# Two products behind each other in every third slot of the second attention

## The chip, the cores and the metric

The kernel runs on one core of a Trainium2 chip. The metric is the time of one execution on the device in microseconds (us). Before the change it is 2932.01 us, the median of three runs (2931.88 to 2933.84).

## The reference, cut to what matters

The input x is 2 x 2048 x 256 in float32. Four residual blocks follow one another: a first attention over 2048 keys, a feed-forward block that ends in a count of spikes, a second attention, and the same feed-forward block again.

```python
x = x + attn_a(layernorm(x))
x = x + ffn(layernorm(x))
x = x + attn_b(layernorm(x))      # the change is here
x = x + ffn(layernorm(x))

def attn_b(x):                    # H = 16 heads, dh = 16, t = 256
    q = (x @ Wq + bq).reshape(b, h, dh, t)      # b = 2, t = 2048 rows laid
    k = (x @ Wk + bk).reshape(b, h, dh, t)      # as (h, dh, t) by a plain reshape
    v = (x @ Wv + bv).reshape(b, h, dh, t)
    attn = softmax(einsum('bhdt,bhds->bhts', k, v) * temperature)
    return einsum('bhdt,bhts->bhds', q, attn).reshape(b, t, d)
```

The second attention weighs the score rows (k times v), takes a softmax along each row, and multiplies q with the weights. That last multiplication is what the kernel calls a product.

## The kernel before, in words

The 4096 rows of x are 32 tiles of 128. A first stage runs the first attention, the first feed-forward block and the projections of the second attention. A second stage (`phase_b` of each engine) runs the second attention of tile i beside the second feed-forward block of an earlier tile. Every engine has its own program, and the programs meet at semaphores.

A tile of the second stage has 32 slots, two for each of its 16 heads, since the 2048 columns of a head's scores are taken in two pieces of 1024. In slot c three engines hand one piece on:

- TensorE (PE) computes the scores: two matmuls of 128x512 into one of three PSUM buffers (`head_scores`, L662). It waits until the buffer's former piece has been read by the exponential, by the semaphore `exp_b`. The order of the three buffers makes that the piece of three slots earlier; only in slot 8 it is that of two slots earlier, and in slot 9 that of four.
- VectorE (DVE) takes the negative maximum of each row of the piece (`head_maxima`, L908).
- ScalarE (ACT) takes the exponential with that maximum as its bias, writes it to the SBUF tile `big`, and sums it (`head_exp`, L1090).

Between the score pieces TensorE has other work, and its place is written out in tables of slots. `UP_B` and `DOWN_B` place the matmuls of the feed-forward block (L617, L628) in slots 4 to 21. `PROD_AT` places the 16 products of a tile (`product`, L642). A product is one head: four fp32 matmuls of 32 columns each, `qw` times 512 columns of `big`, into the four quarters of the PSUM bank `bank_g`. The trace has two records for each, so eight for a product. The first eight heads of a tile are multiplied in slots 22 and on of the tile's own pass (the second list of `PROD_AT`); an entry of 32 means slot 0 of the next pass. The last eight heads are multiplied in slots 6 to 16 of the next pass (the first list). Within a slot the order is: scores, feed-forward, products.

After the last product of a tile ScalarE copies `bank_g` to SBUF (`keep_product`, L1078), one slot behind the last entry of the first list; a DMA then lays it out for the feed-forward block. GpSimd (POOL) weighs q with the row sums (`qw`, L1290) before each half of eight products, and does the spikes and the squares of the feed-forward block.

In the rest of this document "score c" is the start of the two score matmuls of slot c, "maximum c" and "exponential c" the starts of the instructions on the same piece.

Of the kernel before, what the change touches and what calls it, by code (L numbers as in the profile page):

```python
# [53 lines left out]
CPT = H * NCH  # L54
NBUF = 3
HALF = H // 2
# [15 lines left out]
DOWN_A, DOWN_B = [26, 26, 27, 27, 28, 29, 30, 30], [17, 18, 18, 19, 19, 20, 20, 21]  # L72


PROD_AT = [6, 7, 9, 10, 12, 13, 15, 16], [22, 23, 25, 26, 28, 29, 31, 32]


def spike_count(value):
# [26 lines left out]
def build(nc, x, w_in, b_in_col, b_in_row, w_out, b_out, wq, bq_col, wkv, bkv_row, temp, w_fc, w_proj, out):  # L105
# [9 lines left out]
    with ctx:  # L115
# [154 lines left out]
        def need(eng, s, value):  # L270

            if not (isinstance(value, int) and value <= 0):
                eng.wait_ge(s, value)  # L273
# [10 lines left out]
        def tile_at(it, lag):  # L284

            if isinstance(it, int) and not 0 <= it - lag < T:
                return None
            return it - lag
# [228 lines left out]
        def _(pe):  # L517
# [85 lines left out]
            def ffn_transpose(n):  # L603
                pe.wait_ge(ffn_xn, n + 1)
                need(pe, ffn_ysb, n)
                if isinstance(n, int) and n == T:
                    pe.wait_ge(qkv_qf, T)
                transpose2(bank_f, xn).then_inc(ffn_tr, 1)

            def ffn_up(n, f):  # L610

                if f == 0:
                    pe.wait_ge(ffn_xT, n + 1)
                if f == 4:
                    pe.wait_ge(ffn_relu, 2 * n + 1)
                for k in range(KC):
                    last = mm(bank_f[:, (f % 4) * P:(f % 4 + 1) * P], w_fc_sb[:, k, f * P:(f + 1) * P], xnT[:, k, :],  # L617
                              start=(k == 0), stop=(k == KC - 1))
                if f % 4 == 3:
                    last.then_inc(ffn_fc, 1)  # L620

            def ffn_down(n, f):

                if f == 0:
                    pe.wait_ge(ffn_relu, 2 * n + 2)
                if f % 4 == 0:
                    pe.wait_ge(ffn_sq, 2 * n + f // 4 + 1)
                last = mm(bank_f[:, 0:D], hid[:, f * P:(f + 1) * P], w_proj_sb[:, f, :], start=(f == 0), stop=(f == FF // P - 1))  # L628
                if f == FF // P - 1:
                    last.then_inc(ffn_y, 1)  # L630


            def product(i, half, n):

                if n == 0:
                    pe.wait_ge(w_qw, 2 * i + half + 1)
                    if half == 0:
                        need(pe, prod_kept, i)
                        if isinstance(i, int) and i == 0:
                            pe.wait_ge(qkv_qf, T - 2)  # L640
                for sc in range(SC):
                    last = mm(bank_g[32 * sc:32 * sc + 32, :], qw[:, sc * BANK // CH, n, :],  # L642
                              expo[:, HALF * half + n, sc * BANK:(sc + 1) * BANK],
                              start=(half == 0 and n == 0), stop=(half == 1 and n == HALF - 1))
                last.then_inc(prod_done, 1)

            def head_scores(i, par, c):

                if c == 0:
                    if isinstance(i, int):  # L650
                        pe.wait_ge(b_loaded[par], 16 * 17 * (i // 2 + 1))
                    else:
                        pe.wait_ge(b_loaded[par], 8 * 17 * (i - par) + 16 * 17)
                buf, ago = buffers_b[CPT * par + c]
                if isinstance(i, int) and i == 0 and c < ago:
                    last = max(q for q in range(2 * CPT) if buffers_a[q][0] == buf)
                    pe.wait_ge(exp_a, CPT * (T - 2) + last + 1)
                need(pe, exp_b, CPT * i + c - ago + 1)
                row = c // NCH * P
                for k in range(CH // BANK):  # L660
                    col = (c % NCH) * CH + k * BANK
                    last = mm(score[buf][:, k * BANK:(k + 1) * BANK], bstack[:, par, 0, row:row + P],  # L662
                              bstack[:, par, 1, col:col + BANK], start=True, stop=True)
                last.then_inc(scores_b, 1)

            def head_product(i, c):

                for n, at_c in enumerate(PROD_AT[1]):
                    if c == (min(at_c, CPT - 1) if isinstance(i, int) and i == 0 else at_c):
                        product(i, 0, n)  # L670


            def phase_a(it, par, b):
# [12 lines left out]
                for c in range(CPT):  # L686
# [67 lines left out]
                    if head0(it):  # L754
                        head_product(0, c)
# [3 lines left out]
            def phase_b(it, par, _):  # L759
                i, i1, i2 = tile_at(it, 0), tile_at(it, 1), tile_at(it, 2)  # L760
                for c in range(CPT):
                    if i is not None:
                        head_scores(i, par, c)
                    if i2 is not None:
                        if c == 1:
                            ffn_transpose(T + i2)
                        for f in range(FF // P):
                            if c == UP_B[f]:
                                ffn_up(T + i2, f)
                        for f in range(FF // P):  # L770
                            if c == DOWN_B[f]:
                                ffn_down(T + i2, f)
                    if i1 is not None and c + CPT in PROD_AT[1] and not (isinstance(i1, int) and i1 == 0):
                        product(i1, 0, PROD_AT[1].index(c + CPT))
                    if i1 is not None and c in PROD_AT[0]:
                        product(i1, 1, PROD_AT[0].index(c))
                    if i is not None:
                        head_product(i, c)
            iterations(pe, phase_b, first=1)


# [203 lines left out]
        def _(act):  # L985
# [85 lines left out]
            def keep_product(i):  # L1071

                act.wait_ge(prod_done, H * (i + 1))
                need(act, attn_loaded, 16 * 2 * SC * i)
                if isinstance(i, int) and i == 0:
                    act.wait_ge(att_opt, T)
                    act.wait_ge(ffn_x1, T)
                a.activation(prod, bank_g[:, :], ACT.Copy).then_inc(prod_kept, 1)  # L1078

            def head_exp(i, par, c):  # L1080

                if c == 0:
                    need(act, w_sum, 2 * 2 * (i - 1))
                    if isinstance(i, int) and i == 0:
                        act.wait_ge(att_sum, 2 * (T - 1))
                    need(act, prod_done, H * (i - 1) + HALF)
                if c == CPT // 2:
                    need(act, prod_done, H * i)
                act.wait_ge(max_b, CPT * i + c + 1)
                a.activation(expo[:, c // NCH, (c % NCH) * CH:(c % NCH + 1) * CH], score[buffers_b[CPT * par + c][0]][:, :],  # L1090
                             ACT.Exp, bias=nmax[:, par, c // NCH, c % NCH:c % NCH + 1],
                             accum_out=esum[:, par, c // NCH, c % NCH:c % NCH + 1]).then_inc(exp_b, 1)
                if c == 15:
                    row_fac(i, 0)
                if c == 31:
                    row_fac(i, 1)
# [59 lines left out]
            def phase_b(it, par, _):  # L1156
                i, i1, i2 = tile_at(it, 0), tile_at(it, 1), tile_at(it, 2)
                for c in range(CPT):
                    if i is not None:
                        head_exp(i, par, c)  # L1160
                    if i1 is not None and c == PROD_AT[0][-1] + 1:
                        keep_product(i1)
# [294 lines left out]
```

## Time and profile before

| | |
|---|---|
| median of 3 runs | 2932.01 us |
| profiled execution | 2935.42 us, span 2933.6 us |
| PE busy | 2423.0 us (83%) |
| DVE busy | 2521.4 us (86%) |
| ACT busy | 2553.6 us (87%) |
| POOL busy | 1294.2 us (44%) |
| mean granted TensorE clock | 0.959 |
| products (L642), records | 4096, 546.2 us busy |

The second stage begins near 1472 us. Its first maximum starts at 1473.6 us and its last ends at 2888.7 us. In between, 31 tiles follow each other at 42.0 to 43.3 us each. The trace holds all 2048 score matmuls, 1024 maxima and 1024 exponentials of it.

### The profile page before, as it was taken

How to read it: one execution, taken by the hardware profiler on the slowest of the kernel's cores; microseconds unless marked ns; L12 is line 12 of the kernel's file. 1: busy time of each engine (PE TensorE's matmuls, PEld its weight loads, DVE VectorE, ACT ScalarE, POOL GpSimd, SP SyncE). 2: the span in 40 equal slices, each digit the busy share in tenths (PEclk: the TensorE clock that was granted, in tenths of full speed). 3: DMA queues.
4: the chain of work that ended last, by engine and by line, in shares of the span. 5: the costliest groups of instructions: out<-in, count | busy, mean ns of one | idle time of the engine just before them, and what ended most of it. 6: DMA issues, size and time to landing. Idle time of an engine off the chain costs nothing. (4 is left out here: it accounts for less than half of the span.)

```text
span 2933.6 us, 46648 instructions
## 1 busy us (share of the span) xinstructions
PE 2423.0 (83%) x12672; PEld 1062.4 (36%) x12672; DVE 2521.4 (86%) x2596; ACT 2553.6 (87%) x4753; POOL 1294.2 (44%) x1912
## 2 busy tenths in 40 slices
PE   5578777777777777777776999999999999999997
PEld 2234444334433343333431333333333333333333
DVE  4588888999999999999955999989988998999894
ACT  2499889999999999999955999999999999999994
POOL 1136665455544555545541344334434433443444
PEclk9799999999999999999977999999999999999999
DMA  8511221221211111111001111111111111101100
GB/s 202 150 47 49 54 66 55 69 68 47 62 33 39 39 30 37 32 39 39 28 23 49 42 40 32 38 40 39 29 43 39 33 35 40 42 26 42 39 27 13
DMA packets 197198, 139.15 MB, mean 47 GB/s; under 512 B 92419, under 2 KB 186117, under 8 KB 197126
## 3 DMA queue, kind: packets, MB, share of 16 engines
q1 hardware_dynamic: 197126, 138.28, 17.4%
q8 instruction: 33, 0.54, 0.1%
q14 instruction: 39, 0.32, 0.0%
HBM read 92.04 MB, written 41.94 MB: 46 GB/s over the span
## 5 line engine op out<-in xcount | busy, mean ns | idle before, releaser
L908 DVE TENSOR_REDUCE nmax<-score 128x1 f32<-128x1024 f32 x1024 | 1213.8, 1216 | 174.7 <-PE score L662 157.9
L926 DVE TENSOR_REDUCE nmax<-score 128x1 f32<-128x1024 f32 x1024 | 1197.9, 1213 | 121.0 <-PE score L692 113.8
L1090 ACT ACTIVATE big<-score,nmax 128x1024 f32<-128x1024 f32 x1024 | 1138.5, 1119 | 132.9 <-DVE nmax L908 126.5
L1110 ACT ACTIVATE score<-score,nmax 128x1024 f32<-128x1024 f32 x1024 | 1118.5, 1098 | 38.0 <-DVE nmax L926 35.5
L692 PE MATMUL score<-big,shared 128*128 128x512 bf16 x2048 | 634.8, 396 | 273.4 <-ACT score L1110 264.3
L662 PE MATMUL score<-shared 128*128 128x512 bf16 x2048 | 621.4, 391 | 109.5 <-ACT big L1090 81.5
L642 PE MATMUL bank_g<-big,qw 128*32 128x512 f32 x4096 | 546.2, 606 | 2.3 <-POOL qw L1290 1.3
L662 PEld LDWEIGHTS score<-shared 128*128 128x128 bf16 x2048 | 138.8, 98 | 657.2 <-ACT big L1090 523.0
L1232 POOL TENSOR_TENSOR hid<-hid 128x512 f32<-128x512 f32 x128 | 133.0, 1039 | 515.4 <-ACT hid L1056 515.4
L692 PEld LDWEIGHTS score<-big,shared 128*128 128x128 bf16 x2048 | 136.5, 99 | 564.9 <-ACT score L1110 511.8
L617 PEld LDWEIGHTS bank_f<-xnT,w_fc_sb 128*128 128x128 f32 x2048 | 300.3, 200 | 79.0 <-ACT hid L1056 24.4
L617 PE MATMUL bank_f<-xnT,w_fc_sb 128*128 128x128 f32 x2048 | 312.9, 286 | 10.2 <-ACT hid L1056 8.3
L1248 POOL TENSOR_SCALAR spk<-y 128x256 f32<-128x256 f32 x248 | 266.3, 1074 | 24.9 <-POOL cnt L1250 14.9
L628 PE MATMUL bank_f<-w_proj_sb,hid 128*128 128x256 f32 x1024 | 275.4, 382 | 2.1 <-POOL hid L1232 1.0
L1110 ACT ACTIVATION_READ_ACCUMULATOR score<-score,nmax 128x1 f32 x1024 | 219.4, 214 | 0.0
L628 PEld LDWEIGHTS bank_f<-w_proj_sb,hid 128*128 128x128 f32 x1024 | 191.9, 190 | 69.0 <-ACT hid L1056 17.6
L1090 ACT ACTIVATION_READ_ACCUMULATOR big<-score,nmax 128x1 f32 x1024 | 207.9, 203 | 0.0
L1250 POOL TENSOR_TENSOR cnt<-cnt,spk 128x256 f32<-128x256 f32 x248 | 179.8, 725 | 23.3
L642 PEld LDWEIGHTS bank_g<-big,qw 128*32 128x32 f32 x4096 | 81.4, 108 | 219.5 <-issue 217.4
L1056 ACT ACTIVATE hid<-bank_f 128x512 f32<-128x512 f32 x128 | 76.9, 601 | 36.7 <-PE bank_f L617 35.2
L1222 POOL TENSOR_SCALAR var<-mv 128x1 f32<-128x1 f32 x96 | 22.7, 236 | 191.7 <-DVE mv L955 98.4
L1383 POOL TENSOR_TENSOR xin<-x_in,pieces 128x256 f32<-128x256 f32 x32 | 23.4, 731 | 178.6 <-DMA pieces<-shared 143.6
(134 smaller groups left out, 1652.9 us busy)
## 6 DMA issues: line engine op xcount, KB each, us to landing
shared<-q_parts SPq DMA_DIRECT2D x256, 64.0 KB, 2.4
shared<-kb_parts SPq DMA_DIRECT2D x256, 64.0 KB, 2.2
shared<-vb_parts SPq DMA_DIRECT2D x256, 64.0 KB, 2.2
big<-k_parts SPq DMA_DIRECT2D x32, 256.0 KB, 6.5
big<-k_parts SPq DMA_DIRECT2D x64, 128.0 KB, 3.0
kb_parts<-shared SPq DMA_DIRECT2D x96, 64.0 KB, 1.6
vb_parts<-shared SPq DMA_DIRECT2D x96, 64.0 KB, 1.6
shared<-in_x SPq DMA_DIRECT2D x32, 128.0 KB, 2.4
```

What stands on the lines that cost most here:

```text
L617: last = mm(bank_f[:, (f % 4) * P:(f % 4 + 1) * P], w_fc_sb[:, k, f * P:(f + 1) * P], xnT[:, k, :], start=(k == 0), stop=(k == KC - 1))
L628: last = mm(bank_f[:, 0:D], hid[:, f * P:(f + 1) * P], w_proj_sb[:, f, :], start=(f == 0), stop=(f == FF // P - 1))
L642: last = mm(bank_g[32 * sc:32 * sc + 32, :], qw[:, sc * BANK // CH, n, :], expo[:, HALF * half + n, sc * BANK:(sc + 1) * BANK], start=(hal ...
L662: last = mm(score[buf][:, k * BANK:(k + 1) * BANK], bstack[:, par, 0, row:row + P], bstack[:, par, 1, col:col + BANK], start=True, stop=True)
L692: last = mm(score[buf][:, k * BANK:(k + 1) * BANK], qstack[:, par, c // NCH, :], keys[:, b, c // NCH, col:col + BANK], start=True, stop=True)
L908: v.tensor_reduce(nmax[:, par, c // NCH, c % NCH:c % NCH + 1], score[buffers_b[CPT * par + c][0]][:, :], AX.X, ALU.max, negate=True).then_ ...
L926: v.tensor_reduce(nmax[:, par, c // NCH, c % NCH:c % NCH + 1], score[buffers_a[CPT * par + c][0]][:, :], AX.X, ALU.max, negate=True).then_ ...
L1090: a.activation(expo[:, c // NCH, (c % NCH) * CH:(c % NCH + 1) * CH], score[buffers_b[CPT * par + c][0]][:, :], ACT.Exp, bias=nmax[:, par, ...
L1110: a.activation(s[:, :], s[:, :], ACT.Exp, bias=nmax[:, par, c // NCH, c % NCH:c % NCH + 1], accum_out=esum[:, par, c // NCH, c % NCH:c % N ...
L1232: g_.tensor_tensor(h, h, h, ALU.mult).then_inc(ffn_sq, 1)
L1248: ins = g_.tensor_scalar(spk[:, :], y_n, LEVELS[k // 2], 0.0, ALU.is_gt, ALU.add)
L1250: ins = g_.tensor_tensor(cnt[:, :], cnt[:, :], spk[:, :], ALU.add)
```

## The change

The entries of `PROD_AT` come in equal pairs, three slots apart. `head_product` no longer has a special case for the first tile, and the special case for an entry of 32 goes, since no entry is above 31. The loop in `phase_b` of TensorE is written so that two entries of one slot are both issued.

```diff
-PROD_AT = [6, 7, 9, 10, 12, 13, 15, 16], [22, 23, 25, 26, 28, 29, 31, 32]
+PROD_AT = [6, 6, 9, 9, 12, 12, 15, 15], [22, 22, 25, 25, 28, 28, 31, 31]
...
-                    if c == (min(at_c, CPT - 1) if isinstance(i, int) and i == 0 else at_c):
+                    if c == at_c:
                         product(i, 0, n)
...
-                    if i1 is not None and c + CPT in PROD_AT[1] and not (isinstance(i1, int) and i1 == 0):
-                        product(i1, 0, PROD_AT[1].index(c + CPT))
-                    if i1 is not None and c in PROD_AT[0]:
-                        product(i1, 1, PROD_AT[0].index(c))
+                    for n in range(HALF):
+                        if i1 is not None and c == PROD_AT[0][n]:
+                            product(i1, 1, n)
```

Line numbers from L777 on are one lower in the changed kernel (the exponential is L1089, the maximum L907); L642 and L662 stay.

On TensorE, slots 21 to 25 of a tile (`bank_f` is the bank of the feed-forward block, L628 its second matmul), before:

```order
L628 MATMUL bank_f<-w_proj_sb,hid 128x256
L662 MATMUL score<-shared 128x512 x2
L642 MATMUL bank_g<-big,qw 32x512 x4
L662 MATMUL score<-shared 128x512 x2
L642 MATMUL bank_g<-big,qw 32x512 x4
L662 MATMUL score<-shared 128x512 x4
```

The same place now:

```order
L628 MATMUL bank_f<-w_proj_sb,hid 128x256
L662 MATMUL score<-shared 128x512 x2
L642 MATMUL bank_g<-big,qw 32x512 x8
L662 MATMUL score<-shared 128x512 x6
L642 MATMUL bank_g<-big,qw 32x512 x8
```

The second product has moved from behind score 23 to behind score 22, and three score pieces (23, 24 and 25) now stand in a row before the next pair.

On TensorE, slots 5 to 9, where the feed-forward block's first matmuls (L617) stand too, before:

```order
L617 MATMUL bank_f<-xnT,w_fc_sb 128x128 x4
L662 MATMUL score<-shared 128x512 x2
L642 MATMUL bank_g<-big,qw 32x512 x4
L662 MATMUL score<-shared 128x512 x2
L642 MATMUL bank_g<-big,qw 32x512 x4
L662 MATMUL score<-shared 128x512 x2
L617 MATMUL bank_f<-xnT,w_fc_sb 128x128 x2
L662 MATMUL score<-shared 128x512 x2
```

And now:

```order
L617 MATMUL bank_f<-xnT,w_fc_sb 128x128 x4
L662 MATMUL score<-shared 128x512 x2
L642 MATMUL bank_g<-big,qw 32x512 x8
L662 MATMUL score<-shared 128x512 x4
L617 MATMUL bank_f<-xnT,w_fc_sb 128x128 x2
L662 MATMUL score<-shared 128x512 x2
```

Score 7 now waits for both products of slot 6; score 8 and its feed-forward matmuls follow score 7 at once.

On ScalarE, slots 14 to 21 (L1069 is the factor of the row sums, L1061 the copy that ends the feed-forward matmuls), before:

```order
L1090 ACTIVATE big,esum<-score,nmax 128x1024 x2
L1069 ACTIVATE fac<-dlt 128x16
L1090 ACTIVATE big,esum<-score,nmax 128x1024 x2
L1078 ACTIVATE shared<-bank_g 128x512
L1090 ACTIVATE big,esum<-score,nmax 128x1024 x3
```

And now:

```order
L1089 ACTIVATE big,esum<-score,nmax 128x1024 x2
L1068 ACTIVATE fac<-dlt 128x16
L1089 ACTIVATE big,esum<-score,nmax 128x1024
L1077 ACTIVATE shared<-bank_g 128x512
L1089 ACTIVATE big,esum<-score,nmax 128x1024 x4
```

The copy of the finished products stands behind exponential 16 in place of exponential 17.

## Rows read from the trace of the kernel before

**Rows 1.** Busy time by stage: stretch, length, busy of PE, PEld, DVE, ACT, POOL, clock, DMA.

```profile
400.00:1390.00 990.00, 761.41 (x3413) 394.15 (x3411) 915.15 (x937) 942.63 (x1802) 514.24 (x705) 0.97 0.17 45
...
1600.00:2000.00 400.00, 374.88 (x2275) 132.78 (x2276) 363.63 (x360) 367.29 (x668) 161.36 (x269) 1.00 0.13 36
```

**Rows 2.** Groups by line, 1600 to 2600 us: busy, mean ns | idle before, by releaser.

```profile
L908 DVE TENSOR_REDUCE nmax<-score 128x1 f32<-128x1024 f32 x753 | 892.5, 1215 | 86.9 <-PE score L662 74.3 <-POOL dlt L1269 4.0
L1090 ACT ACTIVATE big<-score,nmax 128x1024 f32<-128x1024 f32 x753 | 837.3, 1119 | 76.5 <-DVE nmax L908 71.8
L662 PE MATMUL score<-shared 128*128 128x512 bf16 x1506 | 450.4, 385 | 59.5 <-ACT big L1090 58.2
```

**Rows 3.** Timeline of PE, tile 12 slot 22 on: start, length, engine, line [idle <-releaser].

```profile
2064.91 0.60 PE L662 MATMUL score<-shared 128*128 128x512 bf16 x2
2065.45 1.07 PE L642 MATMUL bank_g<-big,qw 128*32 128x512 f32 x8
2066.45 0.61 PE L662 MATMUL score<-shared 128*128 128x512 bf16 x2
...
2067.98 1.10 PE L662 MATMUL score<-shared 128*128 128x512 bf16 x4
...
2070.01 0.60 PE L662 MATMUL score<-shared 128*128 128x512 bf16 x2
...
2072.60 0.61 PE L662 MATMUL score<-shared 128*128 128x512 bf16 x2 [0.45 <-ACT big L1090]
...
2075.67 1.04 PE L662 MATMUL score<-shared 128*128 128x512 bf16 x4
...
2082.59 0.60 PE L662 MATMUL score<-shared 128*128 128x512 bf16 x2 [0.53 <-ACT big L1090]
```

**Rows 4.** Timeline of DVE in the same stretch.

```profile
2068.62 1.23 DVE L908 TENSOR_REDUCE nmax<-score 128x1 f32<-128x1024 f32 x1 [0.31 <-PE score L662]
2069.77 0.42 DVE L863 BATCH_NORM_STATS2 st<-xin 128x6 f32<-128x256 f32 x1
2070.10 1.21 DVE L908 TENSOR_REDUCE nmax<-score 128x1 f32<-128x1024 f32 x1
...
2076.31 2.36 DVE L908 TENSOR_REDUCE nmax<-score 128x1 f32<-128x1024 f32 x2 [0.31 <-PE score L662]
```

**Rows 5.** Timeline of ACT in the same stretch, and the copy L1078 ahead of it.

```profile
2062.08 0.59 ACT L1078 ACTIVATE shared<-bank_g 128x512 f32<-128x512 f32 x1
2062.56 1.12 ACT L1090 ACTIVATE big<-score,nmax 128x1024 f32<-128x1024 f32 x1
...
2067.18 1.15 ACT L1090 ACTIVATE big<-score,nmax 128x1024 f32<-128x1024 f32 x1
...
2069.89 1.11 ACT L1090 ACTIVATE big<-score,nmax 128x1024 f32<-128x1024 f32 x1 [0.33 <-DVE nmax L908]
...
2071.34 1.11 ACT L1090 ACTIVATE big<-score,nmax 128x1024 f32<-128x1024 f32 x1 [0.25 <-DVE nmax L908]
```

**Rows 6.** Timeline of PE, tile 0, slot 31.

```profile
1523.06 1.93 PE L642 MATMUL bank_g<-big,qw 128*32 128x512 f32 x16
```

**Rows 7.** Timeline of PE, tile 13, slots 6, 8 and 9.

```profile
2085.29 0.59 PE L662 MATMUL score<-shared 128*128 128x512 bf16 x2
...
2088.83 0.60 PE L662 MATMUL score<-shared 128*128 128x512 bf16 x2 [0.41 <-ACT big L1090]
...
2089.71 0.60 PE L662 MATMUL score<-shared 128*128 128x512 bf16 x2
```

**Rows 8.** Timeline of PE, tile 14, slots 3, 4 and 6.

```profile
2123.94 0.60 PE L662 MATMUL score<-shared 128*128 128x512 bf16 x2 [1.34 <-ACT big L1090]
2125.07 0.60 PE L662 MATMUL score<-shared 128*128 128x512 bf16 x2 [0.53 <-ACT big L1090]
...
2129.37 0.59 PE L662 MATMUL score<-shared 128*128 128x512 bf16 x2
```

**Rows 9.** Busy time of three short stretches, columns as in rows 1.

```profile
1954.90:1958.30 3.40, 3.40 (x13) 2.65 (x13) 2.14 (x2) 3.40 (x7) 2.13 (x5) 0.50 0.09 20
...
2722.90:2726.30 3.40, 3.40 (x13) 2.63 (x14) 2.17 (x2) 3.40 (x7) 2.14 (x5) 0.50 0.08 19
```

## The prediction

> **What bounds the kernel now.** I read the busy time by stage first. In the second stage no engine stands out: of 400 us PE is busy 374.9, ACT 367.3 and DVE 363.6, at a granted clock of 1.00 [rows 1]. In the first stage, which the change leaves alone, ACT leads with 942.6 of 990 us [rows 1]. Next I read the groups by line, to see who waits for whom. Scores wait for exponentials, maxima for scores, exponentials for maxima, 58 to 74 us in 1000 us [rows 2]. That is a ring, closed by the three buffers: a score needs the exponential of three slots earlier. So the time is set by the order in which pieces come round, and I followed the ring slot by slot in the timelines of the three engines.
>
> Take tile 12 from score 22 at 2064.91, called 0 from here. The steps of the ring are: from a score to its maximum 0.64 us if DVE is free (2067.98 to 2068.62) [rows 3, 4]; from a maximum to its exponential 1.27 if ACT is free (2068.62 to 2069.89) [rows 4, 5]; from an exponential to the score that reuses its buffer 1.26 (2071.34 to 2072.60) [rows 3, 5]. Maxima in a row start 1.13 apart (2.36 for two, less 1.23 for the last) [rows 4]. On PE a score with one product takes 1.54 (2064.91 to 2066.45) [rows 3]. A score alone takes 0.49: scores 24 and 25 together last 1.10, of which the last 0.61 is score 25 [rows 3].
>
> So three slots with two products cost PE 1.53 + 1.53 + 0.49 = 3.55 us. Three maxima need 3.39 and the ring once round 0.64 + 1.27 + 1.26 = 3.17. PE sets the pace in slots 22 to 31, but with little to spare, and one delay on DVE already shows as PE's wait of 0.45 at score 28 [rows 3]: DVE puts a 0.42 us BATCH_NORM_STATS between maxima 24 and 25, which makes them 1.48 apart [rows 4]. With these steps score 25 comes out at 3.56, score 26 at 5.09 and score 28 at 7.69; the rows have 3.56 (2067.98 + 0.49), 5.10 and 7.69 [rows 3].
>
> **The change, part by part: the pair.** A pair of products is in the trace once, in tile 0, slot 31: its 16 records take 1.93 us against 1.07 for eight [rows 3, 6], so the second product adds 0.86. The next score starts 0.07 before the modelled end of a product (2065.45 + 1.07 against 2066.45) [rows 3]. A score with a pair thus takes 0.54 + 1.93 - 0.07 = 2.40. Three slots now cost PE 2.40 + 0.49 + 0.49 = 3.38, so PE's own work falls by 0.17 per pair. From below the second product could cost that 0.86, from above a whole single one, 1.00 (2065.45 to 2066.45), and the pair's slot 2.54. I take 2.40, since it is the row of the thing itself.
>
> The Trainium skill (TensorE: Matmul & The Clock Gate, part 3 on packing small matmuls) says that a weight load overlaps matmuls in flight only where the row groups differ. All products use all 128 rows, so by that rule the second product's loads would not hide and the pair would come out near 2.54. The pair's row shows 0.86, so here the trace does not agree.
>
> **The ring with pairs.** After a pair three scores come close together: the first at 0, the others 0.49 or more apart. Their maxima stand in line at 0.64, 1.77 and 2.90. The third exponential starts at 2.90 + 1.27 = 4.17 and frees its buffer 1.26 later, at 5.43. That buffer is needed by the score that carries the next pair, and only behind that pair comes the next first score. If T is the time for three slots, the third score of a group stands at T - 2.40, the next third score at 2T - 2.40, and this must not come before 5.43. So T is at least 3.92. It was 3.55. PE waits longer than the pair saves, and DVE and ACT run dry behind the pair.
>
> Slot by slot, from 0 (score, maximum, exponential): 23 at 2.40, 3.04, 4.31; 24 at 2.89, 4.17, 5.44; 25 at 3.56 (exponential 22 at 2.27 [rows 5] plus 1.26, rounded to the row's score), 4.17 + 1.48 = 5.65, 6.92; 26 at 5.96, 6.86, 8.13 (maxima 25 and 26 are 1.21 apart, since the short BATCH_NORM_AGGREGATE stands between); 27 at 6.70, 7.97, 9.24; 28 at 6.92 + 1.26 = 8.18, 9.10, 10.37; 29 at 10.58, 11.22, 12.49; 30 at 11.07, 12.35, 13.62; 31 at 11.63, 13.48. Before, maximum 31 stood at 2076.31 + 1.13 = 2077.44, that is 12.53 [rows 4]. From there to slot 4 the maxima follow one another with the same work between as before, so score 4 of the next tile moves from 17.68 (2082.59) [rows 3] to 18.63. This half of the tile loses 0.95 us; I take 0.9, since the steps are rounded upward.
>
> **The other half, slots 4 to 21.** Here a feed-forward matmul stands in one slot of three and makes it 0.88 (2088.83 to 2089.71) [rows 7]. Three slots cost PE 1.53 + 1.53 + 0.88 = 3.94 before. With pairs PE needs 2.40 + 0.49 + 0.88 = 3.77, and the ring's bound of 3.92 holds again: no gain, no loss. At the entry, score 7 comes 0.87 later, but score 8 waited 0.41 for exponential 6 already [rows 7], stands at the same time, and absorbs it. At the exit the copy of the products goes before exponential 17 in place of 18. It costs ACT 0.48 (2062.08 to 2062.56) [rows 5] in either place, but one slot earlier it delays the buffer of score 20. I followed these slots likewise and find score 22 0.1 later; so 0.1, between -0.3 (nothing lost at the copy and a little of 0.17 per pair kept) and 0.5 (pair at 2.54).
>
> **What costs nothing.** The DMAs behind the copy start up to a slot earlier against the scores, and their result is needed by the BATCH_NORM_STATS at slot 24, which does not wait now [rows 4]; the cover is PE's slots 17 to 24. `qw` is free for rewriting one slot earlier, which only helps. Slot 0 loses its product, but score 1 then waits for exponential 30. Tile 0's own first half stands among waits of the last tile of the first stage; I put it at zero, within 1 us.
>
> **The sum.** 31 first halves by 0.9 and 30 second halves by 0.1 give 28 + 3 = 31 us. The clock adds to it. PE's idle time at slots 2 to 4 is answered by a granted clock of 0.50, the 1.2 GHz level, in seven tiles, the first near 1955 and the last near 2723 us [rows 9]: in tile 14 PE waited 1.34 and 0.53 for exponentials, and score 6 came 4.30 after score 4 (2125.07 to 2129.37), against 2.70 in tile 13 (2082.59 to 2085.29) [rows 3, 7, 8]. That is 1.6 more, of which score 8's wait takes up 0.4. With pairs PE waits about 0.3 more at each of scores 1 and 2. I count each of the seven 0.4 dearer and one more at 1.2: 4 us. Together 35 us, and 2935.4 of the profiled execution becomes 2970.9. That execution lay 3.4 above the median of the runs, so I predict 2932 + 35 = 2967 us.
>
> **The rivals.** *The clock falls in nearly every tile.* For it: the idle time before score 4 grows by 0.6 and its waits stay. Against: tile 13, with the same wait of 0.53 before score 4 [rows 3], kept the full clock, and what is added lies apart from the longest wait. Price: 24 more tiles by 1.2, 29 us, so 2996. The Trainium skill (TensorE: Matmul & The Clock Gate, on psum-queue depth-cycling) describes this case: an engine that idles a little between groups of matmuls swings between both clocks. The trace agrees as far as the seven stretches go.
>
> *The pair costs as much as two singles* (2.54). For it: one row of a pair only. The same steps then give 1.2 and 0.5 per tile, 31 by 1.7 = 53 and the clock's 4: 2989.
>
> *PE bounds throughout, and the pair pays.* For it: PE is the busiest engine of the stage [rows 1]. Then eight pairs by 0.17 over 31 tiles give back 42 us: 2890. It decides once the third exponential of a group frees its buffer within 2 x 3.38 - 2.40 = 4.36 us of the first score in place of 5.43. Against: DVE needs 1.13 for each of the three, and the ring's steps gave every score from 22 to 28 within 0.02.
>
> *A tie.* The other half keeps its 0.17 for four pairs, 0.7, and the first half loses only as much: 2932.
>
> **How the numbers follow.** Forecast 0.70, from 2950 (0.5 per tile and no more of the clock) to 2984 (1.5 per tile); clock 0.09; dear pair 0.07; tie 0.06; pair pays 0.08. No change means within 0.2%, about 6 us, which is what runs of this kernel can tell. So slower 0.86, same 0.06, faster 0.08. The range of 2946 to 2994 holds nearly all of the forecast, the dear pair and the lower part of the clock's case.
>
> **What the profile of the changed kernel would show.** The pair's 16 records at 1.93; score 23 at 2.40 behind score 22; maximum 29 idle for about 1 us before it; PE idle about 1 us before score 28, where it is 0.45 now; the idle time of maxima behind scores up and PE's share in the stage down to near 90%; tile pitches of 43 us and more. I am wrong if score 28 does not wait longer than now, or if the tiles come at under 42 us.

## The result, and the profile after

The change makes the kernel slower: 2974.89 us (median of 4 runs, 2972.49 to 2983.69) against 2931.95, a ratio of 1.0151 with a 95% interval of 1.0129 to 1.0173. That is 43 us. The forecast was 35 (2967 us, in the range of 2946 to 2994). The profiled execution of the changed kernel took 2972.97 us.

The busy time by stage of the changed kernel (columns as in rows 1), its first row in the stretch of [rows 1], the second over most of the second stage:

```profile
1600.00:2000.00 400.00, 362.54 (x2242) 138.28 (x2240) 354.67 (x353) 356.64 (x654) 157.09 (x259) 1.00 0.13 36
...
1600.00:2850.00 1250.00, 1136.35 (x6895) 443.71 (x6894) 1094.23 (x1085) 1104.12 (x2023) 498.34 (x822) 0.98 0.13 36
```

PE, DVE and ACT all have less to do in 400 us than before: 362.5 for 374.9 on PE. Nothing has become a bound by its own work; every engine of the ring waits longer. The groups by line show the same (changed kernel, 1600 to 2600 us, busy, mean ns | idle before, by releaser):

```profile
L907 DVE TENSOR_REDUCE nmax<-score 128x1 f32<-128x1024 f32 x734 | 857.9, 1214 | 119.6 <-PE score L662 110.4 <-POOL dlt L1268 3.5
L1089 ACT ACTIVATE big<-score,nmax 128x1024 f32<-128x1024 f32 x733 | 815.0, 1121 | 107.8 <-DVE nmax L907 107.4
L662 PE MATMUL score<-shared 128*128 128x512 bf16 x1464 | 431.9, 387 | 91.5 <-ACT big L1089 80.4
L642 PE MATMUL bank_g<-big,qw 128*32 128x512 f32 x2928 | 352.0, 598 | 0.0
```

In the same 1000 us there are 734 maxima for 753, each as long as before (1214 ns for 1215). The maxima's wait for scores rose from 74.3 to 110.4 us, the exponentials' for maxima from 71.8 to 107.4, the scores' for exponentials from 58.2 to 80.4 [rows 2].

Where it is lost shows in the timeline of PE in the changed kernel, tile 12 from slot 22 to slot 22 of the next (it answers to [rows 3]):

```profile
2072.29 0.61 PE L662 MATMUL score<-shared 128*128 128x512 bf16 x2
2072.83 1.92 PE L642 MATMUL bank_g<-big,qw 128*32 128x512 f32 x16
2074.68 1.77 PE L662 MATMUL score<-shared 128*128 128x512 bf16 x6
2076.39 1.92 PE L642 MATMUL bank_g<-big,qw 128*32 128x512 f32 x16
2078.24 1.34 PE L662 MATMUL score<-shared 128*128 128x512 bf16 x4
2080.43 0.60 PE L662 MATMUL score<-shared 128*128 128x512 bf16 x2 [0.85 <-ACT big L1089]
2080.97 1.92 PE L642 MATMUL bank_g<-big,qw 128*32 128x512 f32 x16
2082.83 1.67 PE L662 MATMUL score<-shared 128*128 128x512 bf16 x6
...
2087.12 0.60 PE L662 MATMUL score<-shared 128*128 128x512 bf16 x2 [0.23 <-ACT big L1089]
...
2088.25 0.61 PE L662 MATMUL score<-shared 128*128 128x512 bf16 x2 [0.31 <-ACT big L1089]
2089.75 0.61 PE L662 MATMUL score<-shared 128*128 128x512 bf16 x2 [0.89 <-ACT big L1089]
2090.88 0.60 PE L662 MATMUL score<-shared 128*128 128x512 bf16 x2 [0.53 <-ACT big L1089]
...
2115.34 0.60 PE L662 MATMUL score<-shared 128*128 128x512 bf16 x2
```

A pair takes 1.92. Score 23 comes 2.39 behind score 22, score 28 comes 8.14 behind it and had to wait 0.85 for exponential 25, score 29 comes at 10.54 and score 4 of the next tile at 18.59 (17.68 before [rows 3]). Then slots 4 to 22 take 24.46. In the kernel before, the row of the next score 22 stands at

```profile
2106.94 0.61 PE L662 MATMUL score<-shared 128*128 128x512 bf16 x2
```

which is 24.35 behind score 4 at 2082.59 [rows 3]. So this tile lost 0.91 us in the first half and 0.11 in the second. The later tiles at full clock lost as much: 0.9 and 0.1.

DVE in the changed kernel, the same stretch (it answers to [rows 4]):

```profile
2075.32 2.36 DVE L907 TENSOR_REDUCE nmax<-score 128x1 f32<-128x1024 f32 x2 [0.93 <-PE score L662]
2077.60 0.42 DVE L862 BATCH_NORM_STATS2 st<-xin 128x6 f32<-128x256 f32 x1
2077.93 1.21 DVE L907 TENSOR_REDUCE nmax<-score 128x1 f32<-128x1024 f32 x1
...
2083.47 2.36 DVE L907 TENSOR_REDUCE nmax<-score 128x1 f32<-128x1024 f32 x2 [0.87 <-PE score L662]
```

DVE is dry for 0.93 and 0.87 us behind the pairs of slots 22 and 28. In between it works off six maxima (23 to 28) and the statistics without a wait. Maximum 25, the third of its group, starts 2.08 behind its score, where a free DVE takes 0.64: 2077.93 against 2075.85, the last of the three scores in the row from 2074.68 (2074.68 + 1.77 - 0.60). Score 28 waits for what follows from it.

The rest of the loss is the clock. In the changed kernel 16 stretches of the second stage, counted from 1600 us on, stand at a granted clock of 0.50, the 1.2 GHz level, in place of seven; three of them:

```profile
2134.90:2138.30 3.40, 3.40 (x16) 2.97 (x15) 2.40 (x3) 2.98 (x6) 1.87 (x4) 0.50 0.12 39
2309.00:2312.40 3.40, 3.40 (x16) 2.96 (x15) 2.22 (x3) 3.16 (x6) 1.98 (x4) 0.50 0.14 36
2885.80:2889.20 3.40, 3.31 (x12) 2.59 (x13) 2.35 (x3) 3.40 (x7) 2.28 (x6) 0.50 0.00 0
```

From 2309 us on they come in every tile, 44.4 us apart. Scores 4 and 22 of the tile with the first of these three stretches (changed kernel), and score 22 of tile 14 in the kernel before, whose score 4 is at 2125.07 [rows 8]:

```profile
2134.37 0.60 PE L662 MATMUL score<-shared 128*128 128x512 bf16 x2 [0.53 <-ACT big L1089]
...
2160.04 0.61 PE L662 MATMUL score<-shared 128*128 128x512 bf16 x2
```

```profile
2150.63 0.61 PE L662 MATMUL score<-shared 128*128 128x512 bf16 x2
```

A tile with such a stretch takes 25.7 from score 4 to score 22 in place of 24.46, so 1.2 more; before it is 25.6 in place of 24.35, likewise 1.2.

### The profile page after: what moved, and what is told of

It reads as the page before. It is cut to its first block and busy times, and to the rows that moved or that the text cites. A ratio compares the mean times of both kernels' runs of the same rounds, so it can differ in the third digit from the quotient of the medians.

```text
span 2971.2 us, 46648 instructions
## 1 busy us (share of the span) xinstructions
PE 2415.0 (81%) x12672; PEld 1096.8 (37%) x12672; DVE 2514.7 (85%) x2596; ACT 2542.4 (86%) x4753; POOL 1298.0 (44%) x1912
## 5 line engine op out<-in xcount | busy, mean ns | idle before, releaser
L907 DVE TENSOR_REDUCE nmax<-score 128x1 f32<-128x1024 f32 x1024 | 1198.0, 1214 | 221.3 <-PE score L662 207.4
L1089 ACT ACTIVATE big<-score,nmax 128x1024 f32<-128x1024 f32 x1024 | 1138.5, 1120 | 178.0 <-DVE nmax L907 177.1
L662 PE MATMUL score<-shared 128*128 128x512 bf16 x2048 | 615.6, 394 | 153.8 <-ACT big L1089 112.4
L642 PE MATMUL bank_g<-big,qw 128*32 128x512 f32 x4096 | 495.5, 601 | 2.3 <-POOL qw L1289 1.3
L662 PEld LDWEIGHTS score<-shared 128*128 128x128 bf16 x2048 | 140.5, 99 | 611.5 <-ACT big L1089 478.8
L617 PEld LDWEIGHTS bank_f<-xnT,w_fc_sb 128*128 128x128 f32 x2048 | 307.8, 205 | 82.5 <-ACT hid L1055 24.3
L617 PE MATMUL bank_f<-xnT,w_fc_sb 128*128 128x128 f32 x2048 | 319.1, 290 | 10.7 <-ACT hid L1055 8.3
L628 PE MATMUL bank_f<-w_proj_sb,hid 128*128 128x256 f32 x1024 | 275.3, 382 | 2.5 <-POOL hid L1231 1.4
L628 PEld LDWEIGHTS bank_f<-w_proj_sb,hid 128*128 128x128 f32 x1024 | 191.8, 190 | 69.4 <-ACT hid L1055 18.0
L1089 ACT ACTIVATION_READ_ACCUMULATOR big<-score,nmax 128x1 f32 x1024 | 209.2, 204 | 0.0
L642 PEld LDWEIGHTS bank_g<-big,qw 128*32 128x32 f32 x4096 | 107.3, 109 | 264.5 <-issue 262.5
```

The costliest lines, as they stand in the source:

```text
L907: v.tensor_reduce(nmax[:, par, c // NCH, c % NCH:c % NCH + 1], score[buffers_b[CPT * par + c][0]][:, :], AX.X, ALU.max, negate=True).then_ ...
```

## The experiments

The theory is that of the prediction: three buffers close a ring, and a group of three scores behind a pair is held up at its third, at full clock, by 0.9 us in the first half of a tile and 0.1 in the second; the clock adds to it. The rivals are that the clock alone does it, that TensorE's work bounds (so that the cheaper pair pays somewhere), and that both halves lose alike. Each experiment's runs are compared with runs of the kernel before on the same chip (medians 2930.3 to 2931.4).

**Pairs in one list alone.** `e1_second_list`:

```diff
-PROD_AT = [6, 6, 9, 9, 12, 12, 15, 15], [22, 22, 25, 25, 28, 28, 31, 31]
+PROD_AT = [6, 7, 9, 10, 12, 13, 15, 16], [22, 22, 25, 25, 28, 28, 31, 31]
...
```

Here and in `e2`, `e8` and `e9` the special cases for the first tile and for an entry of 32 are back as well; the diffs leave them out.

> Pairs in the second list alone (slots 22 to 31); the first list stays at 6, 7, 9, 10, 12, 13, 15, 16. Ring theory: score 22 to score 4 of the next tile goes from 17.68 to 18.6 us, slots 4 to 22 stay at 24.35, so 31 tiles by 0.9 give 28 us and the time is 2960; with as many stretches at half clock as the changed kernel shows up to 2971. Rival, the clock alone makes the change slow: tiles without a half-clock stretch stay at 42.0 and 42.5 us, and the time is 2932 to 2943.

Measured: 2977.12 us, ratio 1.0149 (1.0129 to 1.0169), above all that was expected (one of the four runs, at 2965.26, lies within it). Tiles at full clock take 42.8 to 43.2, so the ring's part is there. But the clock fell in 25 tiles, from 1825.8 to 2890.7 us; the first and the last, then the whole stage:

```profile
1825.80:1829.20 3.40, 3.40 (x15) 2.89 (x14) 2.13 (x3) 3.24 (x6) 1.98 (x4) 0.50 0.11 35
2890.70:2894.10 3.40, 3.40 (x14) 2.75 (x13) 2.08 (x3) 3.35 (x7) 2.07 (x5) 0.50 0.00 0
...
1600.00:2850.00 1250.00, 1133.73 (x6713) 443.17 (x6841) 1089.33 (x1078) 1111.77 (x2014) 494.17 (x819) 0.97 0.12 36
```

18 more than before by 1.2 are 22 us, and 28 + 22 = 50 beside the measured 46. My allowance for the clock was too small; the run alone does not tell ring and clock apart, and `e8` below does.

`e2_first_list`:

```diff
-PROD_AT = [6, 6, 9, 9, 12, 12, 15, 15], [22, 22, 25, 25, 28, 28, 31, 31]
+PROD_AT = [6, 6, 9, 9, 12, 12, 15, 15], [22, 23, 25, 26, 28, 29, 31, 32]
...
```

> Pairs in the first list alone (slots 6 to 15); the second list stays at 22 to 32. Ring theory: score 4 to score 22 goes from 24.35 to 24.46 us, the rest of a tile stays, 30 tiles by 0.1 give 3 us: 2935, between 2932 and 2940. Rival, TensorE bounds this half and the cheaper pair pays: four pairs by 0.17 over 30 tiles are 20 us, so 2912.

Measured: 2931.97, ratio 1.0005 (0.9996 to 1.0014), 1.3 us above the runs beside it (2930.64) where 3 was expected. Tiles take 42.1 and 42.6 in place of 42.0 and 42.5, and six stretches are at half clock in place of seven, which is worth 1.2. A tile gets nothing back from four cheaper pairs: the rival that TensorE bounds this half (2912) falls.

**A third product.** `e3_third_product`, the changed kernel with

```diff
                     if c == at_c:
                         product(i, 0, n)
+                        if n % 2 == 0:
+                            again(i, n)       # the same four matmuls once more
```

> The changed kernel with a third product in each pair's slot of the second list: the first product of the pair is issued again, so heads 0, 2, 4 and 6 count twice in the output. It adds 0.86 us of TensorE four times a tile, 3.44 us. Ring theory, T = (5.43 + slot)/2: only half of it is seen between groups; slot by slot, score 28 stands at 9.0 and score 29 at 12.3 behind score 22 (8.1 and 10.5 in the changed kernel), the maximum of the next slot 0 2.2 later, 31 tiles by 2.2 are 68 us: 3043, within 12 for the clock. Rival, TensorE bounds: 31 by 3.44 are 107 us, 3082. Rival, VectorE or ScalarE bounds: 2975.

Measured: 3029.75 us, ratio 1.0341 (1.0325 to 1.0356), 55 above the changed kernel. The timeline of PE in a tile of this kernel, slots 22 to 29 (the repeated product is L650, the scores L668):

```profile
2099.35 0.61 PE L668 MATMUL score<-shared 128*128 128x512 bf16 x2
2099.89 1.07 PE L642 MATMUL bank_g<-big,qw 128*32 128x512 f32 x8
2100.77 1.04 PE L650 MATMUL bank_g<-big,qw 128*32 128x512 f32 x8
2101.63 1.04 PE L642 MATMUL bank_g<-big,qw 128*32 128x512 f32 x8
2102.60 1.47 PE L668 MATMUL score<-shared 128*128 128x512 bf16 x6
...
2108.36 0.61 PE L668 MATMUL score<-shared 128*128 128x512 bf16 x2 [0.60 <-ACT big L1097]
...
2111.61 0.60 PE L668 MATMUL score<-shared 128*128 128x512 bf16 x2
```

The second and third product start 0.88 and 0.86 behind the one before. Score 28 stands at 9.01 and score 29 at 12.26, as the ring gives it (9.0, 12.3). Of 3.44 us more on PE a tile grows by 2.1 or 1.7 at full clock: it takes 45.1 and 45.2, alternating, in place of 43.0 and 43.5. The total is 13 below the 3043, just outside the 12 allowed for the clock, since every second tile loses 0.4 less than I had worked out, and only 11 stretches are at half clock. The rivals' 3082 and 2975 are both out.

**The statistics on DVE.** `e4_stats_later`, the changed kernel with

```diff
-                        if c == 24:
+                        if c == 25:
                             ffn_stats_of(T + i1, 1 - par, x3_ready, i1 + 1)
-                        if c == 25:
+                        if c == 28:
                             ffn_mean(T + i1)
```

> The changed kernel with VectorE's two statistics instructions moved from behind maxima 24 and 25 to behind 25 and 28. Ring theory: maximum 25, the third of its group, starts 0.33 us earlier, score 28 stands at 7.8 in place of 8.1 behind score 22, and the tile is 0.3 shorter: 31 tiles give 9 us, 2966. Rival, TensorE or the clock sets this stretch: the work only changes places, 2975.

Measured: 3014.3, ratio 1.0288 (1.0274 to 1.0302), 39 worse than the changed kernel where 9 better was expected. The ring's local step came: score 28 stands at 7.82 behind score 22. But I had moved the mean by three slots and left out who waits for it. Who waited for whom in this kernel, 1600 to 2600 us (total us, times, longest):

```profile
POOL var L1221 <- DVE mv L867: 103.9, 23, 9.1
...
ACT fac L1068 <- POOL dlt L1268: 30.7, 21, 1.5
```

The first of these lines in the changed kernel:

```profile
POOL var L1221 <- DVE mv L867: 25.8, 22, 5.7
```

GpSimd waits 103.9 us for the mean (25.8 in the changed kernel), comes late with `dlt`, and ScalarE waits for that ahead of exponential 0, which it does not do in the changed kernel. 29 stretches at half clock come on top. So the total of this run says nothing against the ring and nothing for it; `e7` repeats it with the mean one slot later only.

**Without the half clock.** `e5_scores_again_after` is the changed kernel, `e6_scores_again_before` the kernel before, each with

```diff
-                for k in range(CH // BANK):
+                for k in {2: (0, 1, 0, 1), 3: (0, 0, 1)}.get(c, (0, 1)):
```

in `head_scores`: matmuls whose operands and buffer are ready anyway are issued twice.

> The changed kernel with TensorE kept busy in the idle time ahead of scores 3 and 4: in every tile both matmuls of score 2 and the first of score 3 are issued twice, with the same result. That adds 0.65 us of matmuls where TensorE waits 0.9 to 1.3 and 0.5. Clock theory: the sixteen half-clock stretches near slot 4 go, each worth 1.2 us, so 2975 - 19 = 2956, and all tiles come at 43.0 and 43.5. Rival, the half clock there is hidden by the ring: 2975. Rival, the added matmuls are themselves on the path: 2975 + 31 by 0.3 = 2984.

> The kernel before with the same matmuls of scores 2 and 3 issued twice. Clock theory: its seven half-clock stretches go, 7 by 1.2 = 8 us, so 2924, faster than both kernels. Rival, the half clock is hidden: 2932. Rival, the added matmuls are on the path: 2940.

Measured: 2954.27 (ratio 1.0082, 1.0069 to 1.0096) and 2920.67 (ratio 0.9963, 0.9949 to 0.9977). The timeline of PE in e5, slots 2 to 4, answers to the last rows of the changed kernel's above:

```profile
2084.75 1.04 PE L662 MATMUL score<-shared 128*128 128x512 bf16 x4 [0.31 <-ACT big L1089]
2086.25 0.82 PE L662 MATMUL score<-shared 128*128 128x512 bf16 x3 [0.46 <-ACT big L1089]
2087.38 0.61 PE L662 MATMUL score<-shared 128*128 128x512 bf16 x2 [0.31 <-ACT big L1089]
```

The scores stand as far apart as before (1.50 and 1.13), so the repeated matmuls cost nothing; the waits shrink from 0.89 and 0.53 to 0.46 and 0.31. No stretch at half clock is left in either kernel between 1600 us and the last maximum, and the tiles of e5 from the third on all come at 43.0 to 43.5 us; the clock over the second stage, of e5 and then of e6:

```profile
1600.00:2850.00 1250.00, 1132.78 (x6953) 441.84 (x7081) 1108.53 (x1099) 1117.71 (x2056) 501.21 (x829) 1.00 0.12 37
```

```profile
1600.00:2850.00 1250.00, 1173.99 (x7127) 425.47 (x7252) 1141.48 (x1126) 1156.42 (x2103) 515.60 (x851) 1.00 0.13 37
```

The clock was worth 20.6 us in the changed kernel (16 by 1.2 is 19) and 9.6 in the kernel before (7 by 1.2 is 8). The 20.6 compares runs on two chips; by the ratios it is 20.2. Some of both gains can lie in the stage's first tiles, since the granted clock from 1472 to 1600 us rose as well, from 0.72 to 0.77 and from 0.70 to 0.77. The rivals, that the half clock is hidden or the added matmuls are on the path, fall in both kernels. At full clock the change costs 2954.3 - 2920.7 = 33.6 us: the clock alone is not the cause. e6 beats both kernels.

**Halves and statistics at full clock.** `e8_second_list_again` and `e9_first_list_again` are `e1` and `e2` with the same scores issued again; `e7_after_again_stats` and `e10_before_again_stats` are `e5` and `e6` with the statistics behind maximum 25 and the mean behind maximum 26.

> Pairs in the second list alone, with the scores of slots 2 and 3 issued again, so that no stretch at half clock is left; the kernel before with the same scores takes 2921 us. Ring theory: 31 tiles by 0.9 = 28, 2949. Rival, the 34 us that the pairs cost at full clock (2954 - 2921) come from both halves alike: 2938.

> Pairs in the first list alone, with the scores of slots 2 and 3 issued again. Ring theory: 30 tiles by 0.1 = 3, 2924. Rival, both halves alike: 2938. Rival, TensorE bounds this half and gets its 0.17 per pair back: 2901.

> The changed kernel with the scores of slots 2 and 3 issued again (2954 us, no half-clock stretch), and VectorE's two statistics instructions moved by one slot only, behind maxima 25 and 26. Ring theory: maximum 25, the third of its group, no longer waits for them; score 28 stands at 7.8 behind score 22 in place of 8.1, the tile is 0.3 shorter, 31 tiles give 9 us: 2945. Rival, the statistics were the loss of the former try by themselves, since GpSimd gets the mean later: 2954 or more.

> The kernel before, with the scores of slots 2 and 3 issued again, and the two statistics instructions behind maxima 25 and 26. Ring theory: maximum 25 starts 0.33 earlier, score 28 needs exponential 25 and stands at 7.4 in place of 7.7 behind score 22, so the tile is 0.3 shorter: 2921 - 9 = 2912. Rival, TensorE's own work bounds slots 22 to 31: 2921.

| | measured us | ratio to the kernel before | expected by the ring |
|---|---|---|---|
| e8, second list | 2948.83 | 1.0058 (1.0044 to 1.0072) | 2949 |
| e9, first list | 2923.62 | 0.9974 (0.9965 to 0.9984) | 2924 |
| e7, changed kernel, statistics | 2945.06 | 1.0045 (1.0032 to 1.0059) | 2945 |
| e10, kernel before, statistics | 2909.88 | 0.9927 (0.9913 to 0.9940) | 2912 |

The second list costs 2948.8 - 2920.7 = 28 us; the rival by which both halves lose alike (2938 each) falls. For the first list the runs give 3 us, but the intervals of e9 and e6 overlap; that it is about 0.1 per tile shows in the traces, where the tiles of e9 come at 42.1 and 42.6 us and those of e6 at 42.0 and 42.5. The rivals of e7 (2954 or more), e9 (2901) and e10 (2921) fall too. PE in e7, scores 22 and 28, and then in e10, scores 22 and 27 with 28:

```profile
2065.11 0.60 PE L662 MATMUL score<-shared 128*128 128x512 bf16 x2
...
2072.92 0.61 PE L662 MATMUL score<-shared 128*128 128x512 bf16 x2 [0.52 <-ACT big L1089]
```

```profile
2096.58 0.61 PE L662 MATMUL score<-shared 128*128 128x512 bf16 x2
...
2103.21 1.34 PE L662 MATMUL score<-shared 128*128 128x512 bf16 x4
```

Score 28 stands at 7.81 in e7 (8.14 with the statistics at slot 24) and at 2103.21 + 1.34 - 0.61 - 2096.58 = 7.36 in e10 (7.69 [rows 3]). A 0.42 us instruction (with the short mean behind it) moved by one slot on an engine that is idle about a tenth of the time is worth 9 to 11 us, because it no longer stands ahead of maximum 25, whose exponential frees the buffer of score 28. e10 is the fastest kernel of this study.

## Why the prediction was right, and where it was off

- **The pair.** 2.40 for a score with a pair; 2.39 came. The one row of a pair in the trace of before [rows 6] gave the right price, and the dear pair (2.54) did not come.
- **The ring in slots 22 to 31.** Score 28 at 8.18 and score 29 at 10.58; 8.14 and 10.54 came. The loss of 0.9 per tile was 0.91, and e8 puts the half at 28 us as the sum had it. The forecast's mechanism, a third score of the group that waits for its buffer, is shown by e3 (the slots move as the ring says when a product is added) and by e7 (score 28 follows maximum 25).
- **The other half.** No gain and 0.1 lost; 0.11 came, and e9 measured 3 us. The rival in which the pair pays needed PE to bound; e2, e9 and e3 speak against it. But the way to the 0.11 was not as forecast, which had one delay, at score 20. Score 18 comes earlier than before, and its maximum does not. Rows of PE (scores 18 and 19) and of DVE (maxima 16 to 18) in the changed kernel, then of PE (score 18) and DVE (maxima 17 and 18) before:

```profile
2109.93 0.60 PE L662 MATMUL score<-shared 128*128 128x512 bf16 x2
...
2111.56 0.60 PE L662 MATMUL score<-shared 128*128 128x512 bf16 x2 [0.16 <-ACT big L1089]
...
2109.04 3.48 DVE L907 TENSOR_REDUCE nmax<-score 128x1 f32<-128x1024 f32 x3 [0.21 <-PE score L662]
```

```profile
2101.97 0.60 PE L662 MATMUL score<-shared 128*128 128x512 bf16 x2
...
2101.74 2.35 DVE L908 TENSOR_REDUCE nmax<-score 128x1 f32<-128x1024 f32 x2 [0.31 <-PE score L662]
```

Behind score 4, score 18 stands at 2109.93 - 2090.88 = 19.05 for 19.38 before: PE is 0.33 ahead by its cheaper pairs. Maximum 18 ends at 21.64 for 21.50, so the lead has only made the line at DVE longer. Scores 19 and 20 then wait for the buffers of exponentials 16 and 17, and it takes 5.41 from score 18 to score 22 in place of 4.97. The 0.11 is what is left of 0.33 won and 0.44 lost; that it met the 0.1 is in part luck.

- **The clock.** This term was mis-sized: 4 us, from one more stretch at half clock and each of the seven 0.4 dearer. It measured about 10: nine more stretches (16 for seven), at the same 1.2 each as before. The argument that failed was that tile 13, with one long and one shorter wait ahead of slot 4, kept the full clock, and that the added waits at scores 1 and 2 lie apart from them. They are short (0.23 and 0.31). The tile of the rows above (tile 13) has all four waits and kept the full clock, but from tile 19 on the tiles of its kind lose it too. e1, which has the added waits too, shows 25 stretches, and e2, which has not, six. That makes it likely that the added waits set the falls off, but it is not shown: no run filled them alone. The rival of a fall in nearly every tile was half right: it held from 2309 us on, and in e1 from 1826 on.
- **Sum.** 31 us by the ring and 10 by the clock are 41 of the measured 43; at full clock, 33.6 is 2.5 more than both halves apart (28.2 and 3.0), and where the 2.5 lie is open. The two profiled executions are 37.6 us apart and not 43, since the one before lay 3.4 above its median and the changed one 1.9 below. The tiles of the kernel before do not all follow each other at 42.0 to 43.3 us, as the section on its profile has it: the first takes 95.6, and three take 41.9. The sum leaves out the first half of that first tile, so it stands.

The Trainium skill (TensorE: Matmul & The Clock Gate, on psum-queue depth-cycling) tells of an engine whose short idle times between groups of matmuls make the clock swing. The trace agrees, and e5 and e6 show the price here: 10 to 21 us.

## What to carry to other kernels

In this ring of three engines and three buffers it was not the work of one engine that counted but when the pieces came: two costs put together bunch the pieces behind them, the last of the bunch waits in line on the next engine, and whatever needs its buffer comes late. Work it out slot by slot with the durations of the trace; a few steps of addition gave every score of slots 22 to 31 within 0.1 us and the ring's part within 3 us. Then look for small work of another engine that stands ahead of the piece which frees a buffer, and for waits of TensorE close together, which can be filled by issuing a ready matmul twice; here that was worth 10 to 21 us.

## What was not expected of the hardware

The stretches at half clock lock onto the tiles. In e1 the 25 of them, and in the changed kernel the 14 from 2309 us on, come 44.4 us apart: a tile with one takes about 44.1 or 44.7 us, and the next tile falls on one again, while the tiles of the changed kernel before 2309 us take 43.0 and 43.5 and only some have one. The changed kernel's runs spread over 11.2 us (mean granted clock 0.950 in the slowest, 0.956 in the profiled one), those of e5 over 3.9. What sets the first stretch of such a row was not tried, and how many the runs without a trace had is not known.
